# LoRA-A products in the spare channels of the short block, for groups of two adapters

**Profiler page.** One profiled execution on the slowest core, in us unless ns is written; L12 is line 12 of the kernel. 1 busy time (PEld: TensorE's weight loads), 2 busy tenths in 40 slices (PEclk: granted clock), 3 DMA queues, 4 the chain that ended last, 5 costly groups with the idle time before them and its releaser, 6 DMA issues.

```text
span 1176.3 us, 26667 instructions
## 1 busy us (share of the span) xinstructions
PE 1132.7 (96%) x8252; PEld 1075.6 (91%) x8253; DVE 618.1 (53%) x1671; ACT 504.0 (43%) x1398; POOL 4.6 (0%) x12
## 2 busy tenths in 40 slices
PE   6999899589999999999999999999999999999997
PEld 6788778479999999999999999999999999999996
DVE  5365554546646464645454546455555555454542
ACT  4233322344535353535353535444444444444442
POOL 0000000000000000000000000000000000000000
PEclk9899999899999999999999999999999999999998
DMA  8432686442322222222223231313131313131310
GB/s 284 165 109 71 206 273 194 133 126 84 80 73 67 73 66 74 66 74 66 75 64 83 57 91 52 92 50 92 50 94 49 93 49 95 51 97 47 92 29 19
DMA packets 100170, 108.96 MB, mean 93 GB/s; under 512 B 18320, under 2 KB 71312, under 8 KB 99130
## 3 DMA queue, kind: packets, MB, share of 16 engines
q1 hardware_dynamic: 91946, 88.60, 26.8%
q10 hardware_dynamic: 6928, 12.76, 2.9%
q0 software_dynamic: 1152, 5.64, 1.6%
HBM read 86.04 MB, written 20.88 MB: 91 GB/s over the span
## 4 chain that ended last, share of the span: by engine, by line
PE 87%; SPq 5%; DMA 4%; issue 2%; DVE 1%; ACT 1%; DVEq 0%; ACTq 0%
PE bank L740 41%; PE bank L783 23%; PE bank L573 4%; PE bank L575 4%; PE bank L574 4%; PE bank L754 3%; DMA x_sorted<-x1o 3%; PE bank L813 3%; DMA bdn<-in_b_down 1%; PE bank L722 1%; PE bank L721 1%; PE bank L696 1%; SPq L381 1%; PE bank L802 1%; SPq L371 1%
## 5 line engine op out<-in xcount | busy, mean ns | idle before, releaser
L1046 ACT ACTIVATE sg<-bank 128x256 f32<-128x256 f32 (+1 forms) x176 | 67.6, 384 | 370.1 <-PE bank L754 369.9
L1427 DVE TENSOR_TENSOR sg<-sg,bank 128x256 f32<-128x256 f32 (+1 forms) x176 | 73.9, 420 | 273.4 <-ACT sg L1046 273.4
L740 PE MATMUL bank<-xt_hi,wg_hi 128*128 128x256 f32 (+1 forms) x704 | 201.1, 286 | 0.0
L740 PE MATMUL bank<-xt_lo,wu_hi 128*128 128x256 f32 (+1 forms) x704 | 198.9, 282 | 0.0
L740 PE MATMUL bank<-xt_lo,wg_hi 128*128 128x256 f32 (+1 forms) x704 | 198.7, 282 | 0.0
L740 PE MATMUL bank<-xt_hi,wg_lo 128*128 128x256 f32 (+1 forms) x704 | 198.0, 281 | 0.0
L740 PE MATMUL bank<-xt_hi,wu_hi 128*128 128x256 f32 (+1 forms) x704 | 197.7, 281 | 0.0
L740 PE MATMUL bank<-xt_hi,wu_lo 128*128 128x256 f32 (+1 forms) x704 | 197.6, 281 | 0.0
L783 PE MATMUL bank<-w_hi,act_hi 128*128 128x274 f32 (+1 forms) x704 | 161.1, 310 | 0.4 <-ACT act_hi L845 0.4
L783 PE MATMUL bank<-w_lo,act_hi 128*128 128x274 f32 (+1 forms) x704 | 152.5, 298 | 0.0
L783 PE MATMUL bank<-w_hi,act_lo 128*128 128x274 f32 (+1 forms) x704 | 151.9, 297 | 0.0
(11 more groups left out here) (208 smaller groups left out, 1837.4 us busy)
## 6 DMA issues: line engine op xcount, KB each, us to landing
bst<-in_b_gu SPq DMA_DIRECT2D x128, 96.0 KB, 3.0
ad<-in_a_down SPq DMA_DIRECT2D x128, 88.0 KB, 2.0
bst<-in_b_gu SPq DMA_DIRECT2D x128, 76.0 KB, 2.6
xs<-in_x SPq DMA_DIRECT2D x136, 64.0 KB, 2.1
x_sorted<-x1o ACTq DMA_DIRECT2D x34, 256.0 KB, 2.3
agu<-in_a_gu SPq DMA_DIRECT2D x128, 64.0 KB, 1.8
xo<-x_sorted SPq DMA_DIRECT2D x128, 64.0 KB, 1.8
out<-xo SPq DMA_DIRECT2D x124, 64.0 KB, 1.6
```

Of the source, the lines that this page charges most:

```text
L740: pe.matmul(part, weights[k][:, c, cols], (xt_hi, xt_lo)[m][:, c, :], start=(c == 0 and n == 0 and part is parts[0]), stop=False, skip_gro ...
L1046: act.activation(sg[f % 2][0:FW[f], :], gu_bank[f % 2][0:FW[f], 0:GT], ACT.Silu).then_inc(silu_done, 1)
L1427: dve.tensor_tensor(s, s, gu_bank[f % 2][0:FW[f], GT:2 * GT], ALU.mult).then_inc(mul_done, 1)
```

**Timings so far.**

| what | value |
|---|---|
| time, median of 3 runs | 1174.69 us (1174.11 to 1176.7) |
| the profiled execution's own time | 1178.09 us |
| its span | 1176.3 us |
| PE busy, share of the span | 1132.7 us, 96% |
| DVE busy | 618.1 us, 53% |
| ACT busy | 504.0 us, 43% |
| chain that ended last, PE's share | 87% |
| granted TensorE clock, mean | 0.983 |

**Task.**

```python
def lora_add(base, inp, A, B):
    Ab = A[layer_idx][lora_indices]
    Bb = B[layer_idx][lora_indices]
    t = jnp.einsum('bri,bni->bnr', Ab, inp)
    return base + jnp.einsum('bor,bnr->bno', Bb, t) * SCALE
gate = lora_add(jnp.einsum('bnh,fh->bnf', x, W_gate), x, A_gate, B_gate)
up = lora_add(jnp.einsum('bnh,fh->bnf', x, W_up), x, A_up, B_up)
act = jax.nn.silu(gate) * up
down = lora_add(jnp.einsum('bnf,hf->bnh', act, W_down), act, A_down, B_down)
```

**Patch.** The channels are turned round so that the 96-wide block is the first, in a table padded to 128 columns. The two adapters' A rows are written into the 32 spare columns of each group's gate and up tables (`tails`), so that `base(g, 0)` gives the LoRA-A products of a two-adapter group in rows 96 to 127 of its bank; other groups still multiply the whole A table. The LoRA-B term of a two-adapter group has three stacked parts of 32 rows. The first two base blocks of a group stand among the last down blocks of the group before, and some steps of `post`, the sums and the copies move accordingly. A-down is loaded in two halves, and SyncE's loads of a group are reordered. Cut to its core:

```diff
-FW = [min(P, F - P * f) for f in range(FB)]
+FW = [F - P * (FB - 1)] + [P] * (FB - 1)
+FX = FB * P
+TAIL = 2 * R
+PE_POST, ACT_POST, DVE_POST = {2: 0, 3: 1, 5: 4, 6: 5}, {2: 0, 4: 3, 5: 4}, {4: 2, 5: 4, 7: 6}
...
+        def tails(tables, agu):
+            rows = agu[:, :, :].rearrange("p b (c q r) -> p q c b r", c=KC, q=2)
+            return [(t[:, :, FW[0]:P].rearrange("p c (s r) -> p c s r", s=2), rows[:, q, :, 4:6, :]) for q, t in enumerate(tables)]
...
-            def load_ad(g, loras):
-                wait(sp, ad_hi_ready, g * FB)
-                wait(sp, ad_lo_ready, g * FB)
+            def load_ad(g, loras, h):
+                if not isinstance(g, int) or g > 0:
+                    done = g * FB + (-FH[1] if h == 0 else 0)
+                    sp.wait_ge(ad_hi_ready, done)
+                    sp.wait_ge(ad_lo_ready, done)
+                f0, f1 = ((0, FH[0]), (FH[0], FB))[h]
                 for j in range(GB):
-                    sp.dma_start(ad[:, j, :, :], d["a_down"][loras[j]]).then_inc(ad_loaded, 16)
+                    sp.dma_start(ad[:, j, f0:f1, :], d["a_down"][loras[j]][:, f0:f1, :]).then_inc(ad_loaded[h], 16)
...
             def load_group(g, par, turn, last):
+                load_b2(g - 1, of_group(g - 1, lora_regs, lora_slot, NC2))
                 loras = of_group(g, lora_regs, lora_slot, NC2)
-                load_ad(g, loras)
-                load_b(g, of_group(g, slot_regs, lora_slot, NC2), 1)
+                load_ad(g, loras, 1)
+                load_b(g, loras, 1)
                 if not last:
                     slots = of_group(g + 1, slot_regs, lora_slot, NC2)
                     load_agu(g + 1, slots)
-                load_b2(g, loras)
+                    load_b(g + 1, slots, 0)
                 store_out(g - 1, 1 - par)
                 if not last:
                     load_x1(g + 1, 1 - par, turn + par)
-                    load_b(g + 1, slots, 0)
+                    load_ad(g + 1, slots, 0)
...
             load_b(0, slots, 1)
-            load_ad(0, of_group(0, lora_regs, lora_slot, NC2))
+            loras = of_group(0, lora_regs, lora_slot, NC2)
+            for h in range(2):
+                load_ad(0, loras, h)
...
-            def lora_a_of(pair):
-                for q in range(2):
-                    dst = m_bank[0][:, q * GT:(q + 1) * GT]
-                    for c in range(KC):
-                        lhs = [x[:, c * 2 + q, :, :].rearrange("p b r -> p (b r)") for x in (agu_hi, agu_lo)]
-                        if pair:
-                            pe.matmul(dst, lhs[0], xt_hi[:, c, :], start=(c == 0), stop=False)
-                            last = pe.matmul(dst, lhs[0], xt_lo[:, c, :], start=False, stop=(c == KC - 1))
+            def base(g, f, first):
+                n, cols = g * FB + f, slice(f * P, (f + 1) * P)
+                wait(pe, mul_done, n - 1)
...
+                dst = gu_bank[(g + f) % 2]
+                terms = [(w, c, k, m, q) for q, w in enumerate(((wg_hi, wg_lo), (wu_hi, wu_lo))) for c in range(KC)
+                         for k, m in ((0, 0), (0, 1), (1, 0))]
...
+                def last_and_lora_a(pair):
+                    last = term(-1)
+                    if not pair:
+                        for q in range(2):
+                            for c in range(KC):
+                                lhs = [x[:, c * 2 + q, :, :].rearrange("p b r -> p (b r)") for x in (agu_hi, agu_lo)]
+                                last = three(m_bank[0][:, q * GT:(q + 1) * GT], lhs, (xt_hi[:, c, :], xt_lo[:, c, :]), c == 0, c == KC - 1)
+                    last.then_inc(lora_a_done, 1)
...
             for g in range(NG):
                 first, last = g == 0, g == NG - 1
-                for f in range(FB):
-                    gate_up(g, f, first)
-                    if not first:
-                        post(g - 1, f)
-                    if f >= 2:
-                        if f == FB - 1 and not last:
-                            transpose_x1(g + 1, (g + 1) % 2, (g + 1) // 2)
-                        down(g, f - 2, first)
+                for f in range(2, FB):
+                    base(g, f, first)
+                    lora_b(g, f)
+                    if not first and f in PE_POST:
+                        post(g - 1, PE_POST[f])
+                    if f == FB - 1 and not last:
+                        transpose_x1(g + 1, (g + 1) % 2, (g + 1) // 2)
+                    down(g, f - 2, first)
                 down(g, FB - 2, first, [0])
                 if not last:
-                    lora_a(g + 1)
+                    base(g + 1, 0, False)
                 down(g, FB - 2, first, [1])
+                if not last:
+                    base(g + 1, 1, False)
+                    lora_b(g + 1, 0)
                 down(g, FB - 1, first)
+                if not last:
+                    lora_b(g + 1, 1)
...
             def split_agu(g):
+                act.reg_load(act_pair, is_pair[0:1, bass.ds(g, 1)])
+                with act.If_eq(act_pair, 0):
...
-                copy(agu_hi[:, :, :, :], agu[:, :, :].rearrange("p b (q r) -> p q b r", r=R)).then_inc(agu_hi_ready, 1)
+                for dst, rows in tails((wg_hi, wu_hi), agu):
+                    last = copy(dst, rows)
+                last.then_inc(tail_hi_ready, 1)
...
-                copy(b_mix[f % 2][0:96, :, 0:FW[f]], bst[h][0:96, :, c0:c0 + FW[f]])
-                copy(b_hi[f % 2][:, :, 0:FW[f]], bst[h][:, :, c0:c0 + FW[f]]).then_inc(b_hi_ready, 1)
+                copy(b_hi[k][:, :, 0:FW[f]], bst[h][:, :, c0:c0 + FW[f]]).then_inc(b_hi_ready, 1)
...
-                lo(b_mix[f % 2][96:P, :, 0:FW[f]], bst[h][96:P, :, c0:c0 + FW[f]], b_hi[f % 2][96:P, :, 0:FW[f]])
-                lo(b_lo[f % 2][:, :, 0:FW[f]], bst[h][:, :, c0:c0 + FW[f]], b_hi[f % 2][:, :, 0:FW[f]]).then_inc(b_lo_ready, 1)
+                dve.scalar_tensor_tensor(b_x[k][:, :, 0:FW[f]], b_hi[k][:, :, 0:FW[f]].bitcast(F32), b_sign[:, bass.ds(g, 1)],
+                                         bst[h][:, :, c0:c0 + FW[f]], ALU.mult, ALU.add).then_inc(b_x_ready, 1)
```

More of the change, by code:

```diff
@@ L41 @@
 FB = (F + P - 1) // P
-FW = [min(P, F - P * f) for f in range(FB)]
+FW = [F - P * (FB - 1)] + [P] * (FB - 1)
+FO = [sum(FW[:f]) for f in range(FB + 1)]
+FX = FB * P
+TAIL = 2 * R
+assert FW[0] + TAIL == P
 SPT = P // SEQ
@@ L55 @@
 WDB = [0, 1, 3, 6, FB]
-WDC = [(a * P, min(b * P, F)) for a, b in zip(WDB, WDB[1:])]
+WDC = [(FO[a], FO[b]) for a, b in zip(WDB, WDB[1:])]
 WO = 6
@@ L72 @@
 K_DPAIR = K_TOK + SPT
-K_END = K_DPAIR + GB
+K_HI = K_DPAIR + GB
+K_END = K_HI + 1
 def constants():
@@ L144, in adaln_ffn_program @@
         ident = Z.place("ident", [P, P], F32)
+        before = Region(nc, Z.at, Z.at + GT * 4)
         mask = Z.place("mask", [P, GT], F32)
+        perm = before.place("perm", [1, NSLOT], I32)
+        tile_adapter = before.place("tile_adapter", [1, NT], I32)
         mask_down = Z.place("mask_down", [P, 2, DR], F32)
-        perm = Z.place("perm", [1, NSLOT], I32)
-        tile_adapter = Z.place("tile_adapter", [1, NT], I32)
         adapter_at = Z.place("adapter_at", [1, NA], I32)
@@ L255, in adaln_ffn_program @@
         xt_lo = Y.place("xt_lo", [P, KC, GT], F32R)
-        b_mix = [Y.place(f"b_mix{k}", [P, 2, P], F32R) for k in range(2)]
         b_hi = [T2.place(f"b_hi{k}", [P, 2, P], F32R) for k in range(2)]
-        b_lo = [Y.place(f"b_lo{k}", [P, 2, P], F32R) for k in range(2)]
+        b_x = [Y.place(f"b_x{k}", [P, 2, P], F32R) for k in range(2)]
         X = Region(nc, x0, y0)
-        wg_hi = X.place("wg_hi", [P, KC, F], F32R)
-        wg_lo = X.place("wg_lo", [P, KC, F], F32R)
+        wg_hi = X.place("wg_hi", [P, KC, FX], F32R)
+        wg_lo = X.place("wg_lo", [P, KC, FX], F32R)
         w2_hi = X.place("w2_hi", [P, FB, W2T], F32R)
@@ L336, in groups, with spans @@
             body(NG - 1, 1, NG // 2 - 1, False, True)
+        def spans(table, c):
+            return (table[:, c, 0:FW[0]], slice(0, FW[0])), (table[:, c, P:FX], slice(FW[0], F))
+        def tails(tables, agu):
+            rows = agu[:, :, :].rearrange("p b (c q r) -> p q c b r", c=KC, q=2)
+            return [(t[:, :, FW[0]:P].rearrange("p c (s r) -> p c s r", s=2), rows[:, q, :, 4:6, :]) for q, t in enumerate(tables)]
         def lora_cols(table, f, u):
@@ L367, in load_agu @@
             def load_agu(g, loras):
-                wait(sp, agu_mixed, g)
-                wait(sp, agu_lo_ready, g)
+                wait(sp, tail_hi_ready, g)
+                wait(sp, tail_lo_ready, g)
                 for j in range(GB):
@@ L544, in _ @@
             loras = of_group(1, lora_regs, lora_slot, NC2)
-            load_ad(1, loras)
+            for h in range(2):
+                load_ad(1, loras, h)
             sp.wait_ge(stage_lo, ST_N)
@@ L727, in gate_up, with term @@
[L727 to L741, removed]
+            def base(g, f, first):
+                n, cols = g * FB + f, slice(f * P, (f + 1) * P)
+                wait(pe, mul_done, n - 1)
```

(188 more changed lines are left out.)

113 lines of the change are left out of this document (46 added, 67 removed).

**Effect.** The kernel now needs 1.7% less time.

The changed kernel takes 1155.32 us (median of four runs, 1154.35 to 1156.1) against 1174.4 us in the runs of before: ratio 0.9832, 95% interval 0.9816 to 0.9848. It is 19 us faster, where 32 us had been forecast, and lies above the range of 1138 to 1150 us.

A forecast was written before the change was run, and what follows sets the result against it. TensorE was taken to bound the kernel in the sixteen groups. Gains of 28.5 + 3.4 + 2 + 2 us less losses of 3 + 1 made 32 us, so 1174.7 - 32 = 1143 us, range 1138 to 1150.

The forecast's parts named there:

- the forecast mechanism: Two-adapter groups: sixteen LoRA-A matmuls leave TensorE, 1.90 us in a steady group; fifteen groups give 28.5 us.
- 2 us for a shorter wait: First group: the 4.0 us wait for the LoRA-A tables shrinks by about 2 us, only a quarter of each being split.
- 2 for a late load: Perhaps 2 us won where a late load of the down table held TensorE before.
- the first group's sum: First group: 3.4 us from its sixteen matmuls at the lower clock, about 2 from a shorter wait, about 3 given back.
- I expect TensorE to wait about 3 us there: First group: eight more SyncE issues for A-down halves stand ahead of the joined weights' loads; TensorE waits about 3 us.
- About 1 us goes to small gaps elsewhere: Outside the first group's added wait: about 1 us lost in small gaps on TensorE.
- The chain that makes t: Last LoRA-A matmul to t's last row, 2.5 us plus a start: covered by half a down and a whole base block.
- the 4 us forecast: Group transitions: the previous group's sums end some 4 us after its last down matmul, behind the first block's VectorE work.
- the strongest rival: All fifteen transitions: VectorE's sums chain and the t chain come late, 2.4 us each, 36 us, 1179 us; slower given 0.03.

**Why the prediction was right in direction and 12 us too far.**

The kernel became 19 us faster because the LoRA-A product of sixteen matmuls was taken off TensorE, which nothing else relieves in a steady group. That was the forecast mechanism, and its price was right: with sixteen such matmuls put back into each group of the changed kernel a steady group took 1.92 us more (1.90 forecast) and the kernel 1184.2 us instead of 1155.3. The same run ended about 9 us above the kernel before (1175.5 beside it): that is what the rest of the change costs. The forecast of 1143 us had put this rest at nothing on balance (2 us for a shorter wait and 2 for a late load, against 3 and 1 us lost). In the profiled runs the first group falls 5.4 us short of its forecast and thirteen steady groups 7.1 us; the first mark and the last stretch give 1.9 back.

**The step that failed first: the first group's sum, 3.4 us for its own matmuls and 2 for a shorter wait, against "I expect TensorE to wait about 3 us there" for the doubled A-down issues.** The added wait was sized rightly: before, TensorE waited 2.4 us in block 4 of that group and now 5.4. But the terms don't add. That wait ends when SyncE's queue has brought the joined weights of block 2 (through ScalarE and VectorE, which work in order), and before the change it had already been a wait for them. So time gained ahead of it is no gain. Of the 5.4 us TensorE brought only 0.9 as far as block 4: the base blocks moved into the stretch at the lower clock that the LoRA-A product and its wait had filled (8.5 us for 6.2), and short waits took more. Those 0.9 us only made the wait longer, and the weights came 2.1 us later, since eight issues more cost SyncE 4.2 us, of which 2.6 were left when it came to these weights. Behind the wait the granted clock was low again, as it was before but for longer (0.53 against 0.66 over the same 5 us), for 0.9 us more. So the group grew by 3.0 us instead of shrinking by 2.4. Three runs show it. With the sixteen matmuls put back, the wait ended 34.7 us after the group's mark, against 34.5 without them: TensorE's work there is worth nothing. Loading the table whole in that group alone gave 4.9 us (1150.4 us); leaving it in halves and issuing the joined weights of two blocks ahead of the next group's loads gave 7.2 us (1148.1 us). Both change nothing but what SyncE issues when. The last run's first group took 57.7 us against 62.9 before, but that order also removes a wait and a low clock which the kernel before had; how much it would have won there was not run.

**The second: "About 1 us goes to small gaps elsewhere".** They came to 0.54 us in a steady group, 7.1 us in thirteen. The trace names no wait of TensorE in them, but the rows tell where they lie. The down blocks cost 0.26 us more per group, as three of them now stand behind a post step or among the next group's blocks, each about 0.1 us above the ordinary 1.61; that was read from rows and not tested. The base blocks, 0.02 us slower each but with two slow ones fewer, cost 0.06, and LoRA-B and post 0.08. With 32 columns added to the rows of the gate tables the base blocks gained 0.2 us per group (55.90 us for 56.08), more than they had lost; so where tables lie moves the pace, though this run doesn't prove that it made the blocks slower in the first place. And every second group takes 0.25 us more than its neighbours (56.18 against 55.94). There VectorE ends the sums of the group before 0.25 us later (14.20 us after the mark for 13.95), and the down block that needs them starts 1.40 us after the last sum in both kinds. The rows thus put that down block behind VectorE's chain; no run tested it, the sums can't be told there from the B table made right behind them, and why VectorE is later in every second group stays open.

**What held.** All groups are of the two-adapter kind: 256 matmuls fewer. The chain that makes t (the small LoRA-A product, masked and split) is covered: ScalarE ends its last row 2.7 us after the base block's last product (638.4 to 641.1 us), and LoRA-B needs it at 641.9. The sums of the group before end 2.0 to 2.3 us after the last down matmul, sooner than the 4 us forecast, and the down block that needs them comes 3.3 us or more after it. So the strongest rival, 2.4 us lost per group and 1179 us, did not happen; of its kind there were the 0.25 us of every second group. The late down table (2.5 us in the second group) no longer holds TensorE: that group took 56.3 us for 59.9. The shorter split of the A table cut a wait of 4.0 us to 1.9, as forecast, in the group where it saved nothing.

The 32 spare columns were nearly free, as assumed. The Trainium skill, "TensorE: Matmul & The Clock Gate", section "LDWEIGHTS (loading the stationary operand)", says that a weight load's time goes by its columns and not by its rows; from its figure of columns / 1.2 ns, 32 more columns make 27 ns, an estimate from that page. The trace agrees on that difference and on the rows, though not on the length of a whole load: before, loads of 96 columns took 162 ns and of 128 columns 188 (26 more), and loads of 96 rows took as long as those of 128 (189). The base block shows almost nothing of the 24 longer loads, as the 96-wide one before took 2.83 us and an ordinary one 2.85; in the profile the loads run beside the matmuls.

**What to carry to other kernels.**

Before crediting work taken off the busiest engine in a start-up group, follow its last wait there through every in-order engine back to the queue that issues the load. If it ends on a queue, the gain is nil until that queue's order is changed; here sixteen matmuls put back ahead of such a wait moved its end by 0.2 us. Look also at the granted clock: what is removed from a low stretch lets other work move into it. Splitting a load into halves frees the buffer earlier and charges the queue by the issue: put what is needed next ahead of what is needed in the next group, and try that order on the kernel before as well. For a rearranged steady loop, allow for losses that no wait shows; here changed neighbours, table addresses and a chain on VectorE came to half a microsecond per group.

**What the runs showed of the hardware that was not expected.**

Splitting the A-down loads saved SyncE nothing per issue: 3.98 us for eight of 88 KB, 8.15 us for sixteen of 40 and 48 KB, about 0.5 us each in both. (Not every load is alike: eight of the B tables, 80 to 92 KB each, took 6.5 us.) TensorE's pace depended on where tables lie: 119.6 ns per 256-column matmul over a base block, and 118.8 with 32 columns added to the rows of two of the four tables, with the same instructions and the granted clock at 1.00; the weight loads lasted 192 and 188 ns.
